# Two table loads of ScalarE and one bias addition of GpSimd, placed at other points of a two-layer transformer kernel

**Profile.** One profiled execution on the slowest core, in us unless ns is written; L12 is line 12 of the kernel. 1 busy time (PEld: TensorE's weight loads), 2 busy tenths in 40 slices (PEclk: granted clock), 3 DMA queues, 4 the chain that ended last, 5 costly groups with the idle time before them and its releaser, 6 DMA issues.

```text
span 422.9 us, 10393 instructions; the slowest of 8 cores (408.0 to 422.9 us)
## 1 busy us (share of the span) xinstructions
PE 333.3 (79%) x3825; PEld 269.6 (64%) x3825; DVE 294.2 (70%) x757; ACT 290.9 (69%) x428; POOL 232.8 (55%) x202
## 2 busy tenths in 40 slices
PE   2767889888888978898969962285889999978593
PEld 1544567666666766676769961154657777877583
DVE  1477898988788988888845557935657788744632
ACT  2369899998999989998932135227658888953532
POOL 3008489797978998899960122003357777860000
PEclk9969899999999999998969885557678888888698
DMA  5333699899999999999999010173446999790000
GB/s 158 86 63 78 149 192 200 198 195 227 183 192 211 207 166 234 214 225 231 208 225 233 17 51 0 46 227 39 109 102 130 164 159 156 171 177 1 2 0 12
DMA packets 215409, 59.62 MB, mean 141 GB/s; under 512 B 204736, under 2 KB 213824, under 8 KB 215360
## 3 DMA queue, kind: packets, MB, share of 16 engines
q1 hardware_dynamic: 215360, 58.96, 71.4%
HBM read 8.49 MB, written 0.13 MB: 20 GB/s over the span
## 4 chain that ended last, share of the span: by engine, by line
PE 47%; DVE 15%; ACT 15%; issue 8%; DMA 7%; POOL 6%; DVEq 0%; SPq 0%; POOLq 0%; ACTq 0%
PE big L830 6%; DMA pT_job<-hl_job 5%; PE small L669 4%; POOL hl_job L628 4%; ACT p_job L1029 4%; PE small L760 3%; PE big L883 3%; PE small L671 3%; PE small L670 3%; PE big L675 3%; PE av L837 3%; ACT hl_job L1027 2%; PE av L838 2%; PE av L839 2%; DVE p_job L1157 2%
## 5 line engine op out<-in xcount | busy, mean ns | idle before, releaser
L628 POOL TENSOR_TENSOR hl_job<-p_job,hl_job 128x128 f16<-128x128 f32 (+7 forms) x128 | 160.3, 1289 | 32.8 <-DVE hl_job L1283 17.5
L1029 ACT ACTIVATE p_job<-p_job,neg_max 128x128 f32<-128x128 f32 (+7 forms) x128 | 92.1, 763 | 0.8 <-DVE neg_max L1157 0.8
L643 POOL TENSOR_TENSOR hl_two<-probs,hl_two 128x1024 f16<-128x1024 f32 (+1 forms) x32 | 52.8, 1652 | 45.4 <-ACT probs L1039 44.0
L1157 DVE CUSTOM_DVE_ANT_0 p_job<-big,mask 128x1024 f32<-128x1024 f32 (+3 forms) x64 | 64.7, 1019 | 10.7 <-PE big L830 10.1
L1027 ACT ACTIVATE hl_job<-p_job,neg_max 128x1024 f16<-128x1024 f32 (+3 forms) x64 | 62.9, 983 | 7.9 <-DVE neg_max L1157 5.9
L837 PE MATMUL av<-v_all,pT_job 128*128 128x65 f16 x576 | 61.4, 196 | 8.1 <-DMA pT_job<-hl_job 8.0
L837 PEld LDWEIGHTS av<-v_all,pT_job 128*128 128x128 f16 x576 | 53.7, 98 | 20.9 <-issue 19.0
L838 PE MATMUL av<-v_all,pT_job 128*128 128x64 f16 x576 | 61.1, 197 | 0.0
L839 PE MATMUL av<-v_all,pT_job 128*128 128x65 f16 x576 | 60.8, 195 | 0.0
L839 PEld LDWEIGHTS av<-v_all,pT_job 128*128 128x128 f16 x576 | 54.4, 100 | 0.0
L838 PEld LDWEIGHTS av<-v_all,pT_job 128*128 128x128 f16 x576 | 54.3, 99 | 0.2
(11 more groups left out here) (336 smaller groups left out, 890.8 us busy)
## 6 DMA issues: line engine op xcount, KB each, us to landing
h_nat<-in_L_ffn_h_w SPq DMA_DIRECT2D x2, 1024.0 KB, 10.0
pT_job<-hl_job SPq DMA_TRANSPOSE x64, 4.8
w_qk<-in_L_attn_Wqkv_w SPq DMA_DIRECT2D x2, 512.0 KB, 6.2
w_nat<-in_L_ffn_w_w SPq DMA_DIRECT2D x3, 256.0 KB, 4.1
x_tok<-in_x SPq DMA_DIRECT2D x2, 256.0 KB, 4.4
w_qk<-in_L_attn_wq SPq DMA_DIRECT2D x8, 64.0 KB, 4.0
w_qk<-in_L_attn_wk SPq DMA_DIRECT2D x8, 64.0 KB, 4.0
w_vo<-in_L_attn_wv SPq DMA_DIRECT2D x1, 512.0 KB, 6.8
```

What stands on the lines that cost most here:

```text
L628: nc.gpsimd.tensor_tensor(hl_of(n, e)[:, WIDTH + columns.start:WIDTH + columns.stop], p_of(n, e)[:, columns], hl_of(n, e)[:, columns], ALU ...
L643: nc.gpsimd.tensor_tensor(part_of(n, size, e, 1), probs_of(n, size, e), part_of(n, size, e, 0), ALU.subtract).then_inc(pl_done, 1)
L1029: nc.scalar.activation(place, place, ACT.Exp, scale=-1.0, bias=bias).then_inc(exp_done, 1)
L1157: nc.vector.tensor_tensor_reduce(out=p_of(n, e)[:, columns], in0=(big, small)[size][e][:, 0:keys], in1=mask[:, S - keys:S], scale=-SCALE, ...
```

**Starting point.**

| what | value |
|---|---|
| time, median of 3 (lowest to highest) | 418.49 us (418.17 to 418.65) |
| span of the profiled execution (slowest core, core 0) | 422.9 us |
| spans of the 8 cores in it | 408.0 to 422.9 us |
| median span and granted TensorE clock, cores 0 to 3 | 418.4 us, 0.897 |
| median span and granted TensorE clock, cores 4 to 7 | 412.0 us, 0.923 |
| TensorE busy | 333.3 us (79%) |
| VectorE busy | 294.2 us (70%) |
| ScalarE busy | 290.9 us (69%) |
| GpSimd busy | 232.8 us (55%) |
| share of the chain that ended last | PE 47%, DVE 15%, ACT 15%, issue 8%, DMA 7%, POOL 6% |

**Computes.**

```python
def reference(x, ...):                       # x: 2 x 1024 x 128
    x = layernorm(x + attention_0(x))        # 16 heads of 64, causal        (LayerNorm 1)
    # quantised linear layer with bias, 128 -> 128
    x_scale = maximum(max(abs(x), axis=-1), 1e-6) / 127.0
    x_q = clip(round(x / x_scale), -128, 127)
    x = layernorm(x + (x_q @ weight_q.T * x_scale * weight_scale + bias))  # (LayerNorm 2)
    x = layernorm(x + attention_1(x))        # 16 heads, blocks of 1024 keys (LayerNorm 3)
    x = layernorm(x + gated_ffn(x))          # SiLU gate, two GELU layers    (LayerNorm 4)
    return x

def layernorm(x):
    return (x - mean(x)) / sqrt(var(x) + 1e-5)
```

**Change tried.** A new kind of step, "table", makes ScalarE apply one function to one column of the identity matrix, after which the function's table is in place. An Exp step is added behind LayerNorm 2, and a Sqrt step behind the last Exp of the second attention, ahead of the FFN's weights. GpSimd's bias addition of step "norm1" waits for xq_ready to reach 3 (the rounded values of both halves are written) instead of for x_dve. VectorE waits for the addition only ahead of the operation that reads it.

```diff
             if n == PAIRS:
-                steps += [("hi2", n - 1), ("drain", 1)]
+                steps += [("hi2", n - 1), ("drain", 1), ("table", ACT.Sqrt)]
...
-    + quant() + [("norm2",)] \
+    + quant() + [("norm2",), ("table", ACT.Exp)] \
     + second_heads() + output(1) + [("norm3",)] + ffn() + [("norm4",)]
...
+        table_in = sb("table_in", [P, 2])
...
                 elif step[0] == "norm1":
-                    pool.wait_ge(x_dve, 1)
                     pool.wait_ge(x_act, 1)
+                    pool.wait_ge(xq_ready, 3)
                     nc.gpsimd.tensor_tensor(x_fb[:, :, :], x_tok[:, :, :], fb_bc[:, :].unsqueeze(1).to_broadcast([P, TB, P]),
                                             ALU.add).then_inc(residual_ready, 1)
...
+                elif step[0] == "table":
+                    act.wait_ge(consts, 3)
+                    nc.scalar.activation(table_in[:, 0:1], ident[:, 0:1], step[1])
...
                 elif kind == "ql":
                     r = slice(4 * w[0], 4 * w[0] + 4)
                     link(tt(z_tok[:, r, :], z_tok[:, r, :], ws_bc[:, :].unsqueeze(1).to_broadcast([P, 4, P]), ALU.mult))
+                    dve.wait_ge(residual_ready, 1)
                     link(tt(z_tok[:, r, :], z_tok[:, r, :], x_fb[:, r, :], ALU.add))
...
                     dve.wait_ge(xq_ready, 3)
-                    dve.wait_ge(residual_ready, 1)
```

**Effect.** New time over old: 1.035, so slower.

The changed kernel takes 433.02 us (median of 4, 431.68 to 435.10) against 418.33 us for the kernel before (median of 4, 417.25 to 418.65): a ratio of 1.035 with a 95% interval of 1.030 to 1.039, so 14.7 us slower. The forecast was 415.1 us. Executions in which half of the chip ran at a lower clock than the other half are left out of all ratios, but not out of the medians beside them.

What follows compares the result with a forecast made beforehand. Chains of short operations on one engine after another, with TensorE nearly always busy in the second attention between, were taken to set the end; gains 1.0 + 1.1 + 1.28 = 3.4 us gave 415.1 us, between 414.0 and 416.9.

Steps and rivals of the forecast that it cites:

- GpSimd's bias addition held up VectorE's q_scale: Around the first LayerNorm: q_scale takes 1.15 us beside the addition; moving the addition behind the rounding gains 1.0 us.
- the load of the Exp table: Start of the second attention: 1.28 us load ahead of ScalarE's first Exp; moved behind the second LayerNorm, gain kept at 1.1 us.
- the load of the Sqrt table: Third LayerNorm: load runs after var_e is ready; ahead of the FFN weights ScalarE idles 3.35 us, so gain 1.28 us.
- the three gains: Bias addition 1.0, Exp table 1.1 and Sqrt table 1.28 us, summed to 3.4 us, all on the path.
- the strongest way to slower: Second attention: TensorE at its low clock one more stretch gives 4 us back, 419.2 us; chance of slower overall 0.02.

**Why the prediction was wrong.**

The main cause of the 14.7 us loss is a buffer, not a step. The change declares table_in, two columns (eight bytes), ahead of most large buffers, and the 59 buffers behind it then begin 32 bytes further on. The first attention's transposes by DMA read from hl_job, which moved from byte 85,504 of each partition, a multiple of 256, to byte 85,536. Each now holds its queue for 2.83 us (median, core 0) instead of 2.41. With nothing but an unused buffer of that size added to the kernel before, the ratio was 1.045 (1.033 to 1.058); with hl_job alone moved by 32 bytes 1.037 (1.029 to 1.044), and by 128 bytes 1.043 (1.037 to 1.049); with the transposes' destination alone moved 1.006 (0.998 to 1.015); and with all three moves but table_in put into existing spare bytes 0.988 (0.983 to 0.993). The engines that write hl_job are no slower where it lies 32 bytes on: a write of GpSimd takes 1,288 ns in the mean against 1,289, and one of ScalarE 984 against 983. So it is its reading by DMA that costs.

Why the transposes count for so much: TensorE and ScalarE wait for them in the first attention. Between the changed kernel and the one before, TensorE's waits for pT_job grew from 8.0 to 23.5 us on core 0, and ScalarE's, which needs a free hl_job, from 1.4 to 12.3 us. The loss shows as a later end of the first attention. The first LayerNorm's variance came at 246.5 to 253.0 us on the 8 cores before and at 265.4 to 270.2 us with the change, 18.0 us later in the mean. The same holds for all runs: it came at 245.8 to 257.0 us on every core of the four kernels whose hl_job begins at a multiple of 256, and at 261.2 to 273.6 us on every core of the four where it does not. From there to the last activation the change gains: on cores 2 to 7 it takes 156.9 instead of 161.0 us in the mean. (Cores 0 and 1 are left out of this figure, as their granted clock in the profile before was 0.86 and 0.87 against 0.92 to 0.94 on the others.) On the same six cores the variance comes 19.2 us later, and 19.2 less 4.0 is 15.2 us, near the 14.7 that were measured.

By the Trainium skill, DMA: Bandwidth & Descriptors, section "How a descriptor splits into AXI transactions", a read is made in transactions of at most 256 bytes that must start at a multiple of 256; a piece of 256 bytes that starts elsewhere is then read in two. The traces agree in so far as the rate of the DMA engines from 60 to 220 us is 197 to 211 GB/s on every core of the four kernels with hl_job at a multiple of 256, and 181 to 191 GB/s on every core of the four others. The same section counts the bytes before the start as fetched in vain, by which 128 bytes of offset should cost more than 32; the transposes held the queue for 2.94 and 2.95 us, so here the measurement decides against a price by bytes. That two reads instead of one are the reason is argued, not shown.

Point by point:

- That GpSimd's bias addition held up VectorE's q_scale, the scale of the quantised layer, for 1.0 us, and would fit behind the rounding: right. The operation went from 1.15 to 0.17 us, and from the first LayerNorm's variance to the second's it is 14.86 instead of 15.83 us on core 0.
- That the load of the Exp table costs nothing behind the second LayerNorm and was worth 1.1 us: right in the main. The evacuation behind it comes 4.17 instead of 4.02 us after the second LayerNorm's square root, so 0.15 us of the load shows. From that square root to the first Exp it took 17.4 to 20.2 us, 18.6 in the mean, on the 40 cores of the five kernels without the moves, and 16.0 to 18.8 us, 17.7 in the mean, on the 24 cores of the three with them. The mean gain of 0.9 us is near the forecast; single cores scatter by more than that, and TensorE's granted clock in 280 to 290 and 290 to 300 us differs from core to core (1.00 and 0.83 on core 2, 0.84 and 0.68 on core 3 before).
- That the load of the Sqrt table was worth 1.28 us: right, and a little more. The third LayerNorm's square root starts 0.28 us behind the variance instead of 1.71, a gain of 1.43 us.
- That the three gains add up to 3.4 us: of the right size. With the addresses kept, the moves gained 1.2% (0.7% to 1.7%), about 5 us.
- That the sum of the three gains, 3.4 us, is the whole of the change, so 415.1 us: this step failed. It put the one line of the diff that is no step, the new buffer ahead of z_tok, at nothing without a reason. In its place the runs showed a term of about plus 18 us: the first attention ends 18.0 us later, by transposes whose source no longer begins at a multiple of 256.
- That the strongest way to slower was TensorE's clock in the second attention: the wrong way. The slowdown lay ahead of the first LayerNorm. There the granted clock was full from 48 to 108 us on core 0 in both kernels. From 60 to 220 us it was 0.97 to 1.00 on the 8 cores before and 0.95 to 0.97 with the change, where TensorE waits more; what part of the loss that lower clock carries was not separated.

**What to carry to other kernels.**

A new buffer in the middle of the declarations is a change to every address behind it. Before pricing what a diff moves in time, work out what it moves in memory, above all the sources of DMA transposes in a stage whose engines wait for them; put small additions behind the large buffers or into spare bytes. When a stage ahead of the first edited step gets slower, look for something that acts on all of the program. Timing the new buffer alone separates the two in a single run.

**What the runs showed of the hardware.**

- A DMA transpose of the first attention, within on-chip memory, holds its queue for 2.34 to 2.51 us (median of each of the 8 cores, four kernels) if its source starts at a multiple of 256 bytes, and for 2.82 to 2.99 us (four kernels) if it starts 32 or 128 bytes behind one. With its destination alone 32 bytes off it takes 2.35 to 2.51 us, no more than the others.
- An operation of VectorE on 8 columns took 1.15 us while GpSimd added 1,024 columns, and 0.17 us without. It ended 0.03 us after GpSimd's. The amax reduction, which ran at the same time, took 1.22 us both with and without the addition beside it.
